# Pair attention of layers 1 to 3: the row maximum is turned before a unit's first scores, the result after its weighing

## The chip, the core and the metric

One kernel runs on one core of a Trainium2 chip. The metric is the device time in microseconds of one execution; lower is better. The program is a whole four-layer perceiver, twelve stages one after the other, in fp32 with some products split into fp16 pairs. The change touches one function, `pair_attention`, which runs three times: the cross attentions of layers 1, 2 and 3.

## The reference, cut to what matters

For each of 16 batches, 64 query rows attend to a context of 1601 keys; the width is 256 in 16 heads of 16. The three stages differ in bias, mask and scale only.

```python
q = split_heads(x @ Wq.T + bq)            # (16, 16, 64, 16)
k = split_heads(ctx @ Wk.T + bk)          # (16, 16, 1601, 16)
v = split_heads(ctx @ Wv.T + bv)
s = where(mask == 0, q @ k.T * scale, -1e9)
out = merge_heads(softmax(s) @ v) @ Wo.T + bo
```

## The kernel before, in words

Two heads make a unit, so that the 2 x 64 query rows of a unit fill 128 partitions; there are 8 units for each of the 16 batches. The keys are cut into four groups: 512, 512, 512 and 65 (13 tiles of 128, the last of 65). For one unit the work is, in order:

- `scores` (line 1556, PE), n = 0 to 3: rough scores of one key group, queries on the partitions, from one third of the fp16 parts (32 rows of 98, or 33 with a mask row). They go to two PSUM buffers in turn, so score n may start only when VectorE has read score n-2.
- `find_top` (L1818, DVE): the maximum over one group, 128x512 or 128x65. Then `join_top` (L1823, DVE): the maximum over the four, negated, which raises the semaphore top_found.
- `place_top` (L1562, PE): that column of 128 maxima is turned into a row by one matmul into `side_ps[96:98, 0:128]`. Then `put_top` (L1752, ScalarE) copies the row into row 96 of `q_parts`, and raises top_placed.
- `weights` (L1571, PE), g = 0 to 3: the exact scores, now with keys on the partitions, with the maximum subtracted by the extra row. Four matmuls for each group (one for the last), into two PSUM buffers in turn. Then `exps` (L1746, ScalarE) takes the exponential to fp32.
- `make_low` (L1534, GpSimd): what the bf16 upper half of the exponentials leaves, as fp16.
- `weigh_high` (L1581, PE): 13 matmuls with the upper halves, and `weigh_low` (L1590, PE): 13 with the rest, into one PSUM buffer. Then `keep_raw` (L1758, ScalarE).

Once for each batch, for the batch before: `share_out` (L1845 and two halves in L1850, DVE) divides by the sums into `mixed`; `turn_result` (L1597, PE) turns `mixed` with two fp32 matmuls into `side_ps[:, 128:256]`, each of which the profile shows as two passes; `put_result` (L1857, DVE) adds the value bias and writes the result.

`do_fill` (L1608 and L1618, PE) computes keys and values of the next batch, 15 pieces, two for each unit but the last; ScalarE rounds a piece to fp16 (L1733, L1739), and VectorE takes what is left (`do_low`, L1831 and L1838). The last batch has no fills.

The order of the work is written out by hand and is the same for every unit; the engines meet at semaphores. I call a step what is done for one value of u. Step u works on three units at once: scores of u+3, weights of u+1, and weighing of u. `place_top` is that of u+2, whose scores were finished in step u-1. Before the change the order in step u is:

- PE: weights 0 and 1; in step 2 turn_result; score 0; weigh_high; fill 2u; weights 2; score 1; weights 3; weigh_low; place_top; score 2; fill 2u+1; score 3.
- ScalarE: exps 0 and 1; rounding of fill 2u; exps 2 and 3; put_top; keep_raw; rounding of fill 2u+1.
- DVE: find_top 0; low part of fill 2u-1; in step 1 share_out; in step 2 put_result; find_top 1; low part of fill 2u; find_top 2 and 3; join_top.
- GpSimd: make_low of u+1, four pieces. SyncE issues the DMAs that lay out queries and keys of the next batch, once for each batch; they wait for the weighing in step 1.

`side_ps` is one PSUM bank for both turns, so the code lets no engine read one half while PE writes the other: the wait for heads_out ahead of place_top in step 2 is for that.

Of the kernel before, what the change touches and what calls it, by code (L numbers as in the profile page):

```python
# [39 lines left out]
UNITS = H // 2  # L40
# [1248 lines left out]
def pair_attention(core, heads, wq, wk, wv, bq, bk, bv, mask=None, scale=None, zero_if_masked=False, split=False):  # L1289
# [16 lines left out]
    with Stage(core, "cross") as s:  # L1306
# [77 lines left out]
        def after(b, u, q, n):  # L1384

            return (b, u + n, q) if u + n < UNITS else (b + 1, u + n - UNITS, 1 - q)
# [14 lines left out]
        with nc.Block() as block:  # L1401
# [148 lines left out]
            def _(pe):  # L1550
# [43 lines left out]
                def turn_result():  # L1594

                    for part in range(2):
                        mm = pe.matmul(side_ps[:, P:2 * P], mixed[:, part, :, :], core.ident[:, :],  # L1597
                                       start=(part == 0), stop=(part == 1))
                    mm.then_inc(mixed_turned, 1)
# [60 lines left out]
                def body(b, q, project, prepare):  # L1660
                    if project and split:
                        pe.wait_ge(ctx_split, NCP * (b + 2))
                    if project and not split:
                        pe.wait_ge(ctx_in, 32 * (b + 1))

                    def do_fill(slot):
                        f = fills[slot]
                        if f is None or not project:
                            return
                        if slot >= 2:  # L1670
                            fill_done(pe, fills[slot - 2], b + 1)
                        fill(*f, 1 - q, fill_ps[slot % 2])

                    for u in range(UNITS):
                        ahead, ahead_2, ahead_3 = (project or u + n < UNITS for n in (1, 2, 3))
                        if u == 5 and project:
                            pe.wait_ge(q_placed, n_q_placed * (b + 2))
                            pe.wait_ge(k_placed, n_placed * (b + 2))
                        if u == 1:
                            pe.wait_ge(k_placed_2, n_placed_2 * (b + 1))  # L1680
                        if u == 0:
                            pe.wait_ge(v_split, NV * (b + 1))
                        if ahead:
                            pe.wait_ge(top_placed, UNITS * b + u + 2)
                            weights(*after(b, u, q, 1), 0)
                            weights(*after(b, u, q, 1), 1)
                        if u == 2:
                            pe.wait_ge(mixed_out, 2 * (b + 1))
                            turn_result()
                        if ahead_3:  # L1690
                            scores(*after(b, u, q, 3), 0)
                        weigh_high(b, u, q)
                        do_fill(2 * u)
                        if ahead:
                            weights(*after(b, u, q, 1), 2)
                        if ahead_3:
                            scores(*after(b, u, q, 3), 1)
                        if ahead:
                            weights(*after(b, u, q, 1), 3)
                        weigh_low(b, u, q)  # L1700
                        if ahead_2:
                            if u == 2:
                                pe.wait_ge(heads_out, b + 1)
                            place_top(*after(b, u, q, 2)[:2])
                        if ahead_3:
                            scores(*after(b, u, q, 3), 2)
                        do_fill(2 * u + 1)
                        if ahead_3:
                            scores(*after(b, u, q, 3), 3)

                pipeline(body)
                pe.wait_ge(mixed_out, 2 * (B + 1))
                turn_result()

            @block.scalar
            def _(act):
# [65 lines left out]
                def body(b, q, project, prepare):  # L1782
                    def do_fill(slot):
                        f = fills[slot]
                        if f and project:
                            if slot == 0:
                                act.wait_ge(k_placed, n_placed * (b + 1))
                                act.wait_ge(k_placed_2, n_placed_2 * (b + 1))
                            high_of_fill(*f, b + 1, 1 - q, fill_ps[slot % 2])

                    for u in range(UNITS):
                        ahead, ahead_2 = (project or u + n < UNITS for n in (1, 2))
                        if ahead:
                            act.wait_ge(mixed_done, UNITS * b + u + 1)
                            exps(*after(b, u, q, 1)[:2], 0)
                            exps(*after(b, u, q, 1)[:2], 1)
                        do_fill(2 * u)
                        if ahead:
                            exps(*after(b, u, q, 1)[:2], 2)
                            exps(*after(b, u, q, 1)[:2], 3)  # L1800
                        if ahead_2:
                            put_top(*after(b, u, q, 2))
                        keep_raw(b, u, q)
                        do_fill(2 * u + 1)
                        if prepare and split:
                            if u == 0:
                                act.wait_ge(ctx_kept[q], 32 * (b // 2 + 1))
                            for n in context_units[u]:
                                context_high(n, b + 2, q)
# [4 lines left out]
            def _(dve):  # L1814
# [109 lines left out]
                def body(b, q, project, prepare):  # L1924
                    def do_low(slot):
                        f = fills[slot]
                        if f and project:
                            low_of_fill(*f, b + 1, 1 - q, fill_ps[slot % 2])

                    for u in range(UNITS):  # L1930
                        ahead_3 = project or u + 3 < UNITS
                        following = after(b, u, q, 3)[:2]
                        if ahead_3:
                            find_top(*following, 0)
                        if u:
                            do_low(2 * u - 1)
                        if u == 1:
                            share_out(b, 1 - q)
                        if u == 2:
                            put_result(b)  # L1940
                        if ahead_3:
                            find_top(*following, 1)
                        do_low(2 * u)
                        if ahead_3:
                            find_top(*following, 2)
                            find_top(*following, 3)
                            join_top(*following)
# [687 lines left out]
```

## Time and profile before

| what | value |
|---|---|
| median of 3 runs | 5531.78 us (5530.22 to 5532.02) |
| profiled execution | 5536.77 us |
| its span, from first to last instruction | 5534.8 us |
| PE busy in the span | 4771.7 us, 86% |
| DVE, ScalarE, GpSimd busy | 57%, 45%, 42% |
| first and last place_top of the three stages | 1417.8 to 2099.1, 2857.8 to 3538.5, 4165.5 to 4846.8 us |

A row of the time line reads: start in us, duration in us, engine, line, operation, output<-inputs, shapes, count; in brackets the idle time of that engine just before it, and the engine that ended it. PEld is PE's load of the stationary operand, which can run beside the matmul before it. Rows with a count above 1 are merged: the duration is that of the whole group. The three stages take a little under 700 us each, of 5534.8.

### The profile page before, as it was taken

The numbers are of one execution on the slowest core, as the hardware profiler recorded it, in microseconds if no ns is written. First come the engines' busy times: TensorE is split into PE (matmuls) and PEld (weight loads), VectorE is DVE, ScalarE is ACT, GpSimd is POOL, SyncE is SP. The second block draws the span as 40 slices with busy tenths as digits, with TensorE's granted clock in tenths as the row PEclk, the third lists the DMA queues.
The fourth block names the chain that finished last, engine by engine and source line by source line (L and its number), as shares of the span: only waits on it lengthen the run. The fifth ranks groups of instructions, "written<-read, shape, count | busy, mean of one in ns | idle before, by whom it ended". The sixth has DMA issues, their size and how long they took to land. (4 is left out here: it accounts for less than half of the span.)

```text
span 5534.8 us, 109977 instructions
## 1 busy us (share of the span) xinstructions
PE 4771.7 (86%) x43448; PEld 3295.6 (60%) x43448; DVE 3142.0 (57%) x6656; ACT 2467.0 (45%) x5263; POOL 2334.5 (42%) x2354
## 2 busy tenths in 40 slices
PE   5788888795899997779979999859979999978898
PEld 3466666684566666646646666535545666667565
DVE  4666666344666664444456666555556666645444
ACT  2454545321556662144436665422225666512454
POOL 1466667400466661033316666413315666600332
PEclk9899999866999996689989999769989999966899
DMA  1433332101334330011033343111114333300110
GB/s 52 155 94 110 94 110 86 35 1 36 84 106 110 102 84 8 3 61 45 30 81 95 97 115 104 29 35 47 42 38 107 102 96 97 82 14 2 54 46 30
DMA packets 233174, 375.88 MB, mean 68 GB/s; under 512 B 82576, under 2 KB 149496, under 8 KB 232506
## 3 DMA queue, kind: packets, MB, share of 16 engines
q1 hardware_dynamic: 232768, 370.26, 23.5%
q8 instruction: 280, 4.59, 0.3%
q14 instruction: 126, 1.03, 0.1%
HBM read 208.73 MB, written 28.54 MB: 43 GB/s over the span
## 5 line engine op out<-in xcount | busy, mean ns | idle before, releaser
L1818 DVE TENSOR_REDUCE cross_top_parts<-cross_score_ps 128x1 f32<-128x512 f32 (+1 forms) x1536 | 863.7, 572 | 665.7 <-PE cross_score_ps L1556 663.5
L1534 POOL TENSOR_TENSOR cross_probs_low<-cross_probs 128x512 f16<-128x512 f32 (+1 forms) x768 | 656.8, 879 | 973.4 <-ACT cross_probs L1746 973.0
L1534 POOL TENSOR_TENSOR cross_probs_low<-x_norm_t 128x512 f16<-128x512 f32 (+1 forms) x768 | 658.3, 878 | 340.5 <-ACT x_norm_t L1746 340.1
L1556 PE MATMUL cross_score_ps<-cross_k_rows,cross_q_parts 33*128 33x512 f16 (+3 forms) x1536 | 521.4, 347 | 37.1 <-DVE cross_top_parts L1818 24.0
L2176 PE MATMUL ffn_up_ps<-ffn_xnt_high,ffn_w_up_high 128*128 128x512 f16 x992 | 390.8, 394 | 149.9 <-POOL ffn_w_up_low L2133 83.6
L1571 PE MATMUL cross_weight_ps<-cross_q_parts,cross_k_rows 98*128 98x128 f16 (+3 forms) x4992 | 493.4, 226 | 15.1 <-DVE cross_v_parts L1838 9.0
L2279 DVE TENSOR_TENSOR ffn_hid_low<-ffn_hid_piece,ffn_hid_high 128x512 f16<-128x512 f32 (+1 forms) x384 | 384.9, 1009 | 198.8 <-ACT ffn_hid_piece L2231 99.4
L1571 PEld LDWEIGHTS cross_weight_ps<-cross_q_parts,cross_k_rows 98*128 98x128 f16 (+3 forms) x4992 | 342.2, 101 | 173.3 <-issue 105.3
L2194 PE MATMUL ffn_out_ps<-ffn_w_down_high,ffn_hid_high 128*128 128x256 f16 (+1 forms) x1536 | 419.7, 273 | 8.2 <-DVE ffn_hid_low L2279 8.2
L1141 DVE TENSOR_REDUCE cross_top_parts<-cross_score_ps 128x1 f32<-128x512 f32 (+1 forms) x512 | 281.7, 572 | 247.0 <-PE cross_score_ps L821 238.1
L2194 PE MATMUL ffn_out_ps<-ffn_w_down_low,ffn_hid_high 128*128 128x256 f16 (+1 forms) x1536 | 418.5, 272 | 0.0
L2194 PE MATMUL ffn_out_ps<-ffn_w_down_high,ffn_hid_low 128*128 128x256 f16 (+1 forms) x1536 | 418.4, 272 | 0.0
L1733 ACT ACTIVATE cross_k_high<-cross_fill_ps,cross_bias_cols 128x512 f16<-128x512 f32 (+1 forms) x384 | 228.0, 596 | 372.9 <-PE cross_fill_ps L1608 372.9
L2176 PE MATMUL ffn_up_ps<-ffn_xnt_low,ffn_w_up_high 128*128 128x512 f16 x992 | 390.0, 393 | 0.0
L1746 ACT ACTIVATE x_norm_t<-cross_weight_ps 128x512 f32<-128x512 f32 (+1 forms) x768 | 352.3, 512 | 83.5 <-PE cross_weight_ps L1571 83.5
L2176 PE MATMUL ffn_up_ps<-ffn_xnt_high,ffn_w_up_low 128*128 128x512 f16 x992 | 389.2, 392 | 0.0
L1746 ACT ACTIVATE cross_probs<-cross_weight_ps 128x512 f32<-128x512 f32 (+1 forms) x768 | 351.0, 511 | 25.0 <-PE cross_weight_ps L1571 24.9
L1739 ACT ACTIVATE cross_v_parts<-cross_fill_ps 128x512 f16<-128x512 f32 (+1 forms) x336 | 190.5, 567 | 369.9 <-PE cross_fill_ps L1618 369.9
L837 PE MATMUL cross_weight_ps<-cross_q_parts,cross_k_rows 128*128 128x128 f16 (+1 forms) x1664 | 247.0, 227 | 122.3 <-POOL cross_ctx_low L774 72.2
L1618 PE MATMUL cross_fill_ps<-cross_w_high,cross_ctx_high 128*128 128x256 f16 (+1 forms) x1248 | 341.7, 274 | 4.4 <-DVE cross_k_low L1831 3.4
L1618 PE MATMUL cross_fill_ps<-cross_w_high,cross_ctx_low 128*128 128x256 f16 (+1 forms) x1248 | 339.9, 272 | 0.0
L1618 PE MATMUL cross_fill_ps<-cross_w_low,cross_ctx_high 128*128 128x256 f16 (+1 forms) x1248 | 339.8, 272 | 0.0
(305 smaller groups left out, 10723.6 us busy)
## 6 DMA issues: line engine op xcount, KB each, us to landing
cross_k_rows<-cross_k_high SPq DMA_DIRECT2D x768, 100.1 KB, 2.2
cross_k_rows<-cross_k_low SPq DMA_DIRECT2D x384, 100.1 KB, 2.2
cross_ctx_high<-kept_ctx_high SPq DMA_DIRECT2D x45, 800.5 KB
cross_ctx_low<-kept_ctx_low SPq DMA_DIRECT2D x45, 800.5 KB
x_res<-in_ctx SPq DMA_DIRECT2D x48, 512.0 KB, 5.5
cross_ctx<-in_ctx_t SPq DMA_DIRECT2D x15, 1601.0 KB, 7.9
kept_ctx_high<-cross_ctx_high SPq DMA_DIRECT2D x16, 800.5 KB, 10.2
kept_ctx_low<-cross_ctx_low SPq DMA_DIRECT2D x16, 800.5 KB, 11.5
```

The lines of the kernel that those rows point to most:

```text
L837: pe.matmul(out, k_rows[b % 2][:, t * P:t * P + m], q_parts[:, u, b, :, :], start=True, stop=False)
L1141: dve.tensor_reduce(top_parts[:, u % 2, n:n + 1], score_ps[n % 2][:, 0:w], AX.X, ALU.max).then_inc(part_found, 1)
L1534: pool.tensor_tensor(probs_low[u % 2][0:m, t0:t0 + k, :], probs[u % 2][0:m, t0:t0 + k, :], upper_half(m, u % 2, t0, t0 + k), ALU.subtract) ...
L1556: pe.matmul(score_ps[n % 2][:, 0:w], q_parts[q][rows, u, :, :], k_rows[q][rows, u, a:a + w], start=True, stop=True).then_inc(scored, 1)
L1571: mm = pe.matmul(weight_ps[g % 2][0:m, (t - t0) * P:(t - t0 + 1) * P], k_rows[q][:, u, t * P:t * P + m], q_parts[q][:, u, :, :], start=Tru ...
L1618: mm = pe.matmul(bank[0:m, (t - t0) * D:(t - t0 + 1) * D], cp[q][:, c, t * P:t * P + m], wp[:, c, D:], start=(c == 0 and j == 0), stop=(c ...
L1733: act.activation(piece_of(k_high, n), bank[:, 0:w], ACT.Identity, bias=bias_cols[:, 1, c2:c2 + 1]).then_inc(k_high_done, 1)
L1746: act.activation(probs[u % 2][0:m, t0:t0 + k, :], weight_ps[g % 2][0:m, 0:k * P], ACT.Exp, scale=1 / KV_SCALE).then_inc(exp_done, 1)
L1818: dve.tensor_reduce(top_parts[:, u % 2, n:n + 1], score_ps[n % 2][:, 0:w], AX.X, ALU.max).then_inc(part_found, 1)
L2176: mm = pe.matmul(bank[0:w, :], wp[:, c, part * hidden + a:part * hidden + a + w], xp[:, c, h * BANK:(h + 1) * BANK], start=(c == 0 and j = ...
L2194: mm = pe.matmul(out_ps[t % 4][:, 0:D], hp[0:w, f, t * P:(t + 1) * P], wp[0:w, f, :], start=(f == 0 and j == 0), stop=(f == NF - 1 and j = ...
L2279: dve.tensor_tensor(hid_low[0:w, f, h * BANK:(h + 1) * BANK], piece, high, ALU.subtract).then_inc(hid_split, 1)
```

## The change

In step u, `place_top` goes from behind weigh_low to between weights 1 and score 0, on ScalarE `put_top` goes from behind exps 3 to behind exps 1, and `turn_result` (step 2) goes from between weights 1 and score 0 to behind weigh_low. `put_result` goes from between find_top 0 and find_top 1 of step 2 to ahead of find_top 0 of step 3. The waits that guard `side_ps` move along: place_top of step 3 waits for heads_out, and turn_result waits for the copied maximum as well.

```diff
@@ tensor, in body, for u in range(UNITS)
                             weights(*after(b, u, q, 1), 0)
                             weights(*after(b, u, q, 1), 1)
-                        if u == 2:
-                            pe.wait_ge(mixed_out, 2 * (b + 1))
-                            turn_result()
+                        if ahead_2:
+                            if u == 3:
+                                pe.wait_ge(heads_out, b + 1)
+                            place_top(*after(b, u, q, 2)[:2])
                         if ahead_3:
                             scores(*after(b, u, q, 3), 0)
                         weigh_high(b, u, q)
...
                         weigh_low(b, u, q)
-                        if ahead_2:
-                            if u == 2:
-                                pe.wait_ge(heads_out, b + 1)
-                            place_top(*after(b, u, q, 2)[:2])
+                        if u == 2:
+                            pe.wait_ge(mixed_out, 2 * (b + 1))
+                            pe.wait_ge(top_placed, UNITS * b + u + 3)
+                            turn_result()
                         if ahead_3:
                             scores(*after(b, u, q, 3), 2)
@@ scalar
                             exps(*after(b, u, q, 1)[:2], 1)
+                        if ahead_2:
+                            put_top(*after(b, u, q, 2))
                         do_fill(2 * u)
                         if ahead:
                             exps(*after(b, u, q, 1)[:2], 2)
                             exps(*after(b, u, q, 1)[:2], 3)
-                        if ahead_2:
-                            put_top(*after(b, u, q, 2))
                         keep_raw(b, u, q)
@@ vector
                         following = after(b, u, q, 3)[:2]
+                        if u == 3:
+                            put_result(b)
                         if ahead_3:
                             find_top(*following, 0)
                         if u:
                             do_low(2 * u - 1)
                         if u == 1:
                             share_out(b, 1 - q)
-                        if u == 2:
-                            put_result(b)
                         if ahead_3:
                             find_top(*following, 1)
```

## Rows read from the trace of the kernel before

**Rows 1.** Windows: one batch of the first stage, and most of its last batch.
```profile
core 0: us, PE busy (x) PEld busy (x) DVE busy (x) ACT busy (x) POOL busy (x), PEclk, DMA share, GB/s
1766.10:1809.00 42.90, 42.23 (x486) 27.65 (x482) 28.84 (x60) 25.93 (x64) 27.40 (x32) 1.00 0.38 103
...
2078.00:2106.00 28.00, 22.73 (x244) 16.11 (x243) 12.10 (x25) 12.37 (x32) 19.30 (x23) 0.54 0.00 1
```

**Rows 2.** Line 1571 (weights): what ended its idle time: us in total, times.
```profile
  ACT cross_q_parts L1752: 10.8, 18
  DVE cross_v_parts L1838: 9.7, 45
```

**Rows 3.** Instructions on the tile side_ps: count, duration min/median/max in ns, first and last start.
```profile
L1562 PE MATMUL cross_side_ps<-cross_ident_down,cross_top_cols x384: 217/217/266, 1417.8 to 4846.8; 128*2 128x128 bf16 x128, 128*1 128x128 bf16 x64
L1752 ACT ACTIVATE cross_q_parts<-cross_side_ps x384: 269/269/271, 1418.0 to 4847.2; 2x128 f16<-2x128 f32 x128, 1x128 f16<-1x128 f32 x64
L1597 PEld LDWEIGHTS cross_side_ps<-ident,cross_mixed x204: 190/192/338, 1439.9 to 4854.6; 128*128 128x128 f32 x102
```

**Rows 4.** Time line, PEld and DVE, from score 1 of step 7 into step 0.
```profile
1770.40 0.09 PEld L1556 LDWEIGHTS cross_score_ps<-cross_k_rows,cross_q_parts 33*128 33x128 f16 x1
...
1771.43 0.41 DVE L1838 TENSOR_TENSOR cross_v_parts<-cross_fill_ps,cross_v_parts 65x256 f16<-65x256 f32 x1
1771.79 0.69 DVE L1818 TENSOR_REDUCE cross_top_parts<-cross_score_ps 128x1 f32<-128x512 f32 x1
...
1771.96 0.46 PEld L1571 LDWEIGHTS cross_weight_ps<-cross_q_parts,cross_k_rows 98*128 98x128 f16 x8 [0.30 <-issue]
1772.53 0.09 PEld L1556 LDWEIGHTS cross_score_ps<-cross_k_rows,cross_q_parts 33*128 33x128 f16 x1
...
1772.64 0.16 DVE L1823 TENSOR_REDUCE cross_top_cols<-cross_top_parts 128x1 bf16<-128x4 f32 x1
```

**Rows 5.** Time line, PEld and DVE, end of step 0 and start of step 1.
```profile
1775.70 0.08 PEld L1562 LDWEIGHTS cross_side_ps<-cross_ident_down,cross_top_cols 128*2 128x2 bf16 x1
1775.85 0.09 PEld L1556 LDWEIGHTS cross_score_ps<-cross_k_rows,cross_q_parts 33*128 33x128 f16 x1
...
1778.07 0.16 DVE L1823 TENSOR_REDUCE cross_top_cols<-cross_top_parts 128x1 bf16<-128x4 f32 x1
...
1778.26 0.09 PEld L1556 LDWEIGHTS cross_score_ps<-cross_k_rows,cross_q_parts 33*128 33x128 f16 x1
```

**Rows 6.** Time line, POOL, DVE and PEld, share_out in step 1 and start of step 2.
```profile
1778.93 2.04 POOL L1534 TENSOR_TENSOR cross_probs_low<-cross_probs 128x512 f16<-128x512 f32 x2 [1.44 <-ACT cross_probs L1746]
...
1780.18 1.06 DVE L1850 TENSOR_TENSOR cross_mixed<-cross_raw,cross_share 64x256 f32<-64x256 f32 x1
...
1782.60 0.45 PEld L1571 LDWEIGHTS cross_weight_ps<-cross_q_parts,cross_k_rows 98*128 98x128 f16 x8
1783.01 0.53 PEld L1597 LDWEIGHTS cross_side_ps<-ident,cross_mixed 128*128 128x128 f32 x4
1783.85 0.09 PEld L1556 LDWEIGHTS cross_score_ps<-cross_k_rows,cross_q_parts 33*128 33x128 f16 x1 [0.31 <-DVE cross_top_parts L1818]
...
1783.96 0.16 DVE L1823 TENSOR_REDUCE cross_top_cols<-cross_top_parts 128x1 bf16<-128x4 f32 x1
```

**Rows 7.** Time line, DVE and PEld, put_result and the starts of steps 3 and 4.
```profile
1785.08 0.28 DVE L1857 TENSOR_TENSOR heads<-cross_side_ps,cross_v_bias 128x128 f32<-128x128 f32 x1
...
1789.01 0.45 PEld L1571 LDWEIGHTS cross_weight_ps<-cross_q_parts,cross_k_rows 98*128 98x128 f16 x8
...
1789.39 0.16 DVE L1823 TENSOR_REDUCE cross_top_cols<-cross_top_parts 128x1 bf16<-128x4 f32 x1
1789.57 0.09 PEld L1556 LDWEIGHTS cross_score_ps<-cross_k_rows,cross_q_parts 33*128 33x128 f16 x1
...
1794.34 0.09 PEld L1556 LDWEIGHTS cross_score_ps<-cross_k_rows,cross_q_parts 33*128 33x128 f16 x1 [0.28 <-DVE cross_top_parts L1818]
...
1794.45 0.16 DVE L1823 TENSOR_REDUCE cross_top_cols<-cross_top_parts 128x1 bf16<-128x4 f32 x1
```

**Rows 8.** Time line, DVE, share_out's first half in the last batch.
```profile
2077.27 2.74 DVE L1850 TENSOR_TENSOR cross_mixed<-cross_raw,cross_share 64x256 f32<-64x256 f32 x1
```

## The prediction

> **What bounds the kernel now.** I first read the windows, to see which engine a batch rests on. A batch of a stage takes 42.9 us, and PE is busy for 42.23 of them at a granted clock of 1.00 [rows 1]. Three stages of 16 batches are touched; 15 of 16 batches prepare the next one, 45 in all, and the last of each stage is shorter, at a clock of 0.54 [rows 1]. So there is next to no idle PE time to win in 45 batches, and whatever makes PE wait for longer is paid in full. What could be won is in the waits for the copied maximum: the weights waited for put_top 18 times for 10.8 us in all [rows 2], 6 times in each last batch and never in the other 45. That is the ceiling of the gain, if nothing else moved.
>
> Next I read the time line of one batch (batch 8 of the first stage), step by step, asking one question: at the moment at which score 0 starts, where place_top is to stand from now on, has DVE already joined the maximum that place_top turns? That maximum belongs to the unit whose score 3 was the last thing PE did in the step before, with only eight weight matmuls in between. The step starts are of two kinds.
>
> Late starts, in steps 0, 2 and 4. In step 0 score 0 is loaded at 1772.53, which is 0.05 us behind the end of find_top 2 (1771.79 + 0.69 = 1772.48) [rows 4]. So score 0 already waits for DVE, and 0.05 us is what the semaphore takes from DVE to PE. join_top ends only at 1772.80, 0.27 us after score 0 was loaded [rows 4]. Step 2 is alike: score 0 at 1783.85, join_top done at 1784.12, 0.27 later [rows 6]; and step 4: 1794.34 and 1794.61, again 0.27 [rows 7].
>
> On-time starts, in steps 1, 3, 5, 6 and 7. In step 1 join_top ends at 1778.23 and score 0 is loaded at 1778.26 [rows 5]; in step 3 it ends at 1789.55 against 1789.57 [rows 7]. That is 0.02 or 0.03 us before score 0, less than the semaphore's 0.05. All batches but the last of each stage show these same offsets to 0.01 us (the first batch of a stage apart, whose step 0 finds the maximum ready).
>
> **The change, part by part.** place_top itself costs PE the same in both places. Behind weigh_low its load stands 0.15 us ahead of that of score 2 [rows 5], and I take 0.15 between it and score 0 as well; 0.15 is saved behind weigh_low, and 0.15 paid ahead of score 0. The bounds are 0.08, the load alone [rows 5], and 0.22, its matmul's full length [rows 3]; 0.15 is measured against the same neighbour, a score. What differs is the wait, and whether the saving arrives.
>
> On-time steps: place_top starts 0.05 behind join_top, hence 0.03 us behind where score 0 stood. Net +0.03 (0.15 saved, 0.15 paid, 0.03 waited). Steps 1, 5, 6 and 7: 4 x 0.03 = 0.12 us for each batch.
>
> Late steps: place_top starts 0.27 + 0.05 = 0.32 us behind where score 0 stood, and score 0 0.15 behind that: +0.47. The 0.15 saved behind weigh_low doesn't help here, since DVE, not PE, set that start. In step 7 the chain runs from score 1 (1770.40) over find_top 1, the low part of a fill (1771.43 to 1771.84) and at once find_top 2 (1771.79) [rows 4]; score 2, which would come earlier, isn't in it, nor is the start of the weights, which wait for that low part (45 waits for L1838 [rows 2]). The same holds in step 3 for step 4. In step 1 DVE works without a break from find_top 0 over share_out to join_top, so there too the late start hangs on score 0 of step 1. Steps 0, 2 and 4: 3 x 0.47 = 1.41 us.
>
> share_out gives some of it back. Its first half started at 1780.18 and ended at 1781.24; GpSimd's pair of make_low ended at 1780.97 [rows 6], so the half ended 0.27 us behind GpSimd, as if it had waited for it. The weights, from which make_low follows, are not held by place_top in the same step, but share_out is (0.03 + 0.15 later against them). If the half's end hangs on GpSimd, it ends 0.18 us less late than its start: -0.18. The bounds are -0.18 and 0 (its end hangs on its start); the row is nearer to the first, since 1.06 us is long for 256 elements. The Trainium skill, "SBUF — State Buffer", in its part on the port pair that DVE and GpSimd share, says that the pair is locked for a whole instruction and the loser fully blocks; by that the term is -0.18, and the row agrees; by a port that is only shared in bandwidth it would be 0, and the sum 8 us higher.
>
> turn_result in step 2. Where it stood it cost nothing: score 0 waited for DVE behind it for 0.31 us [rows 6]. Behind weigh_low it stands in a stretch in which PE is the bound. Its price: from the start of the eight weight loads to the first turn load 0.41 us (1782.60 to 1783.01), the four turn loads 0.53 [rows 6], then 0.11 to a score's load as after weights (1789.01 + 0.45 to 1789.57 [rows 7]), and 0.05 more for the longer fp32 stream; less the 0.56 that weights to score takes without it: 0.54 us. The low end is 0.44, four loads at their spacing of 0.11 with all else hidden; the high end 0.77, four loads of 192 ns [rows 3] one after the other. I take 0.54, since the loads are seen to overlap.
>
> put_result and its wait. place_top of step 3 now waits for heads_out, and put_result stands on DVE behind join_top, so that score 0, weigh_high and all behind them wait for both. join_top ends at 1789.55 [rows 7]; an instruction of DVE that waits for nothing starts some 0.05 before the end of the one ahead of it (1771.84, 1771.79 [rows 4]); put_result takes 0.28 [rows 7]; the semaphore 0.05. So place_top is loaded at 1789.55 - 0.05 + 0.28 + 0.05 = 1789.83 and score 0 at 1789.98, +0.41 against 1789.57. Without the overlap it would be 0.46; were put_result done ahead of join_top, 0.18. Step 3 in all: -0.15 (place_top gone from behind weigh_low in step 2) + 0.54 + 0.41 = +0.80. In step 2 DVE loses 0.28 us of work, but nothing there waited for it: join_top of step 2 follows PE's score 3.
>
> Costed at nothing: put_top on ScalarE, 0.27 us [rows 3], now stands ahead of the rounding of fill 2u, which waits for matmuls that PE issues behind weigh_high; if that cover went, it would cost at most its 0.27 in a step. turn_result's wait for the copied maximum: copied over 2 us earlier. No DMA is moved, and neither SP's nor POOL's order changes; both shift with the steps.
>
> The last batches: the 10.8 us of rows 2 (0.6 for each) can go, but place_top waits for join_top there as well, and turn_result is run at half clock behind weigh_low. I take 0, between -3.6 and +3 us for each.
>
> **Sum.** For each batch 0.12 + 1.41 - 0.18 + 0.80 = 2.15 us; 45 x 2.15 = 97 us. The profiled execution took 5536.8 (span 5534.8 and 2.0 around it), so it would take 5634; the median stands 5.0 lower, so 5531.8 + 97 = 5629. A batch would take 45.05 us in place of 42.9.
>
> **The rivals.** A measurement of this kernel can tell some 0.2% (11 us) from no change.
>
> A, faster. The waits for the copied maximum go and nothing takes their place: -10.8, 5521 us. The mechanism is the long lead between copy and weights, its place the last batch, and the point from which it decides is a join_top that ends 0.05 us or more before score 0's old start, in all steps, with turn_result hidden. Against it: in rows 4, 6 and 7 join_top is up to 0.27 late.
>
> B, slower by less. In the late steps DVE uses the earlier score 2, and the 0.15 comes back: 3 x 0.15 x 45 = 20 us less, 5609. For it: score 2 does move. Against it: find_top 2 began at once behind its predecessor [rows 4].
>
> C, only the turn costs. Maxima are ready in time, and 45 x 0.54 = 24 us is left: 5556. Against it: as A.
>
> D, the turn's loads lie bare: 4 x (0.19 + 0.11) = 1.20 in place of 0.54, 30 us more, 5659. Against it: four loads of 0.19 took 0.53 us together [rows 6]. The Trainium skill, "TensorE: Matmul & The Clock Gate", in its part on packing small matmuls, says that a load overlaps matmuls in flight only where the row group differs, and the turn uses the same rows as its neighbours; by that rule this rival would be the outcome, and the row speaks against it.
>
> E, share_out falls into the next pair of GpSimd and takes 2.74 us, as in the last batch [rows 8], in place of 1.06: 1.68 x 45 = 76 us more, 5705. It decides from the point at which its start slips past 1780.97 (0.8 us); my shift against GpSimd is 0.18.
>
> **How the numbers follow.** Forecast 0.74, A 0.02, B 0.08, C 0.03, D 0.06, E 0.04, and 0.03 for what I don't see (a clock that falls as PE idles more, 42.2 of 45.1 us busy; it was 0.54 at 22.73 of 28.00 [rows 1]). The forecast's own bounds: the turn -4 to +10, share_out up to +8, put_result +2, the last batches -11 to +9. Not all meet, so 5605 to 5655 holds most of the forecast and B, some 8 in 10. Slower: 0.74 + 0.08 + 0.03 + 0.06 + 0.04 = 0.95; same 0.02; faster 0.03.
>
> **What the profile would show.** If right: waits of place_top for top_cols in every step, 0.3 us long in steps 0, 2 and 4; one for heads in step 3 of about 0.25; a batch of 45 us; PE's busy time the same; no waits of weights for put_top; share_out's first half near 0.9 us; turn loads between weigh_low and score 2, 0.54 us. B would show late steps of 0.32, D a turn of 1.2 us, E a half of 2.7. I am wrong if the batch takes 43 us or less, or if the steps that were on time become late.

## The result, and the profile after

The changed kernel takes 5729.5 us in the median (5724.2 to 5733.5, 4 runs) against 5531.9 us before: a ratio of 1.036 (95% interval 1.034 to 1.037), slower by some 198 us. The direction was forecast, the size was not: the forecast was 97 us more, 5629 us, in a range of 5605 to 5655. The profiled execution has a span of 5726.9 us; that of before had 5534.8.

PE is busy for 125 us more, though it issues the same 43448 matmuls. From the page's first part, of the changed kernel:

```profile
span 5726.9 us, 110025 instructions
...
PE 4896.4 (85%) x43448; PEld 3336.5 (58%) x43448; DVE 3132.2 (55%) x6656; ACT 2445.3 (43%) x5263; POOL 2336.7 (41%) x2354
```

More busy time for the same work is the first sign of something that the forecast didn't have. It said that PE's busy time would stay the same.

**The waits.** What ended the idle time ahead of place_top (line 1562) in the changed kernel, in us and times, and then the same for the weights (line 1571). This view adds the idle time of the weight loads (PEld) to that of the matmuls (PE) and lists pieces above 0.15 us alone:

```profile
  DVE cross_top_cols L1824: 196.7, 292
  DVE heads L1858: 24.1, 96
```
```profile
  ACT cross_q_parts L1753: 3.4, 3
```

The matmuls by themselves, in us, times and longest, in the changed kernel and then in the kernel before:

```profile
PE cross_side_ps L1562 <- DVE cross_top_cols L1824: 86.2, 142, 1.0
```
```profile
PE cross_weight_ps L1571 <- ACT cross_q_parts L1752: 4.8, 6, 1.1
```

So place_top waits for the joined maximum some three times a batch, in the late steps, and once a batch for put_result, in step 3; in the on-time steps the wait is too short for the list. The 10.8 us of [rows 2] are 4.8 us of the matmuls and 6.0 of the loads, and 3 of the matmuls' 6 waits stand at the start of a stage and not in its last batch. Those 3 are what is left in the changed kernel: 3.4 us. The 86.2 us of place_top are not all new: they contain what score 0 and the turn of the result used to fill or to wait for at the same place.

**The step starts, one by one.** Time line of PEld and DVE in the changed kernel, batch 7 of the first stage, starts of steps 0 and 1. The first two rows and those of step 1 answer to [rows 4, 5].

```profile
1759.71 0.16 DVE L1824 TENSOR_REDUCE cross_top_cols<-cross_top_parts 128x1 bf16<-128x4 f32 x1
...
1759.92 0.08 PEld L1562 LDWEIGHTS cross_side_ps<-cross_ident_down,cross_top_cols 128*2 128x2 bf16 x1 [0.44 <-DVE cross_top_cols L1824]
1760.07 0.09 PEld L1556 LDWEIGHTS cross_score_ps<-cross_k_rows,cross_q_parts 33*128 33x128 f16 x1
...
1765.46 0.16 DVE L1824 TENSOR_REDUCE cross_top_cols<-cross_top_parts 128x1 bf16<-128x4 f32 x1
...
1765.67 0.08 PEld L1562 LDWEIGHTS cross_side_ps<-cross_ident_down,cross_top_cols 128*2 128x2 bf16 x1
1765.82 0.09 PEld L1556 LDWEIGHTS cross_score_ps<-cross_k_rows,cross_q_parts 33*128 33x128 f16 x1
```

place_top is loaded 0.05 us behind the end of join_top (1759.87 and 1759.92; 1765.62 and 1765.67), and score 0 another 0.15 behind it, as worked out. In step 2 the loads have their longest pause, 1.12 us (the matmuls idle for 0.95 of it), and step 3 waits for put_result:

```profile
1770.00 0.45 PEld L1571 LDWEIGHTS cross_weight_ps<-cross_q_parts,cross_k_rows 98*128 98x128 f16 x8
...
1771.36 0.16 DVE L1824 TENSOR_REDUCE cross_top_cols<-cross_top_parts 128x1 bf16<-128x4 f32 x1
...
1771.57 0.08 PEld L1562 LDWEIGHTS cross_side_ps<-cross_ident_down,cross_top_cols 128*2 128x2 bf16 x1 [1.12 <-DVE cross_top_cols L1824]
...
1777.65 0.16 DVE L1824 TENSOR_REDUCE cross_top_cols<-cross_top_parts 128x1 bf16<-128x4 f32 x1
1777.72 0.28 DVE L1858 TENSOR_TENSOR heads<-cross_side_ps,cross_v_bias 128x128 f32<-128x128 f32 x1
...
1778.06 0.08 PEld L1562 LDWEIGHTS cross_side_ps<-cross_ident_down,cross_top_cols 128*2 128x2 bf16 x1 [0.33 <-DVE heads L1858]
1778.20 0.09 PEld L1556 LDWEIGHTS cross_score_ps<-cross_k_rows,cross_q_parts 33*128 33x128 f16 x1
```

The late steps 0 and 4 stand between them. Row of step 4:

```profile
1783.31 0.08 PEld L1562 LDWEIGHTS cross_side_ps<-cross_ident_down,cross_top_cols 128*2 128x2 bf16 x1 [0.75 <-DVE cross_top_cols L1824]
```

**The same stretch at two clocks.** A useful ruler is the stretch from the load of score 0 in one step to that in the next: PE does the same work in each of the 45 passes. In the kernel before, the passes of a stretch agree to 0.02 us, but for three at the cold start of a stage and some from step 7 to 0 that are up to 0.09 longer. In the changed kernel three of the eight stretches have two lengths. Windows of it over four such passes, two of step 0 to 1 and two of step 4 to 5:

```profile
core 0: us, PE busy (x) PEld busy (x) DVE busy (x) ACT busy (x) POOL busy (x), PEclk, DMA share, GB/s
1760.07:1765.82 5.75, 5.75 (x57) 3.08 (x56) 3.02 (x6) 3.31 (x9) 3.43 (x4) 1.00 0.03 7
1854.67:1862.01 7.34, 7.34 (x58) 3.53 (x57) 3.02 (x6) 3.14 (x9) 3.43 (x4) 0.77 0.03 7
1783.45:1790.86 7.41, 7.41 (x69) 5.28 (x68) 3.15 (x7) 2.64 (x8) 3.27 (x4) 0.77 0.52 121
1879.62:1885.40 5.78, 5.78 (x69) 4.26 (x69) 3.16 (x7) 2.62 (x8) 3.27 (x4) 1.00 0.41 97
```

The long pass has the same instructions, PE is busy in all of it, no other engine does notably more, and the granted clock is 0.77 in place of 1.00. The third of these passes, cut where the clock changes, shows its two levels, 2.4 and 1.2 GHz:

```profile
1783.45:1783.88 0.43, 0.43 (x5) 0.20 (x5) 0.00 (x0) 0.41 (x2) 0.43 (x1) 1.00 0.74 164
1783.88:1787.29 3.41, 3.41 (x28) 2.67 (x28) 0.88 (x2) 0.17 (x2) 1.44 (x2) 0.50 0.30 71
1787.29:1790.86 3.57, 3.57 (x42) 2.41 (x39) 2.27 (x5) 2.06 (x6) 1.39 (x2) 1.00 0.70 164
```

It fell 0.6 us behind the 0.75 us pause of the loads shown above. Within the 45 batches the clock fell 64 times, each time between 0.5 us ahead of and 1.3 us behind the load of score 0 in step 0, 2 or 4 (11, 28 and 25 times), and never in the kernel before. Such a fall costs about 1.6 us. All stretches in us (differences of score 0's load times; passes over 0.5 us above the short ones are counted as long):

| stretch, score 0 of step | before | forecast | after, short passes | after, long passes |
|---|---|---|---|---|
| 0 to 1 | 5.72 | 5.75 | 5.75 | 14 |
| 1 to 2 | 5.60 | 5.89 | 5.90 | 0 |
| 2 to 3 | 5.71 | 6.51 | 6.48 | 28 |
| 3 to 4 | 4.78 | 5.25 | 5.25 | 0 |
| 4 to 5 | 5.74 | 5.77 | 5.77 | 25 |
| 5 to 6 | 5.74 | 5.77 | 5.77 | 0 |
| 6 to 7 | 5.74 | 5.77 | 5.77 | 0 |
| 7 to 0 | 3.84 | 4.31 | 4.27 | 0 |
| batch | 42.88 | 45.02 | 44.96 | |

So the short passes make 45 x 2.08 = 94 us, and what lies above them 114 us, of which 6 were there before: 108 us from the clock. Together 202 us; the last batches of the three stages gave back 1.5 in all, and outside the three stages, where nothing was changed, the profiled execution was some 8 us faster than that of before: that makes the 192 us between the two spans.

### The profile page after: what moved, and what is told of

Read it like the earlier page. It is cut to its first block and busy times, and to the rows that moved or that the text cites. A ratio compares the mean times of both kernels' runs of the same rounds, so it can differ in the third digit from the quotient of the medians.

```text
span 5726.9 us, 110025 instructions
## 1 busy us (share of the span) xinstructions
PE 4896.4 (85%) x43448; PEld 3336.5 (58%) x43448; DVE 3132.2 (55%) x6656; ACT 2445.3 (43%) x5263; POOL 2336.7 (41%) x2354
## 5 line engine op out<-in xcount | busy, mean ns | idle before, releaser
L1556 PE MATMUL cross_score_ps<-cross_k_rows,cross_q_parts 33*128 33x512 f16 (+3 forms) x1536 | 539.2, 354 | 16.5 <-DVE cross_top_parts L1819 14.5
L1571 PE MATMUL cross_weight_ps<-cross_q_parts,cross_k_rows 98*128 98x128 f16 (+3 forms) x4992 | 505.0, 230 | 12.8 <-DVE cross_v_parts L1839 7.3
L1618 PE MATMUL cross_fill_ps<-cross_w_high,cross_ctx_high 128*128 128x256 f16 (+1 forms) x1248 | 356.0, 285 | 3.8 <-DVE cross_k_low L1832 2.8
L1618 PE MATMUL cross_fill_ps<-cross_w_low,cross_ctx_high 128*128 128x256 f16 (+1 forms) x1248 | 354.4, 284 | 0.0
L1618 PE MATMUL cross_fill_ps<-cross_w_high,cross_ctx_low 128*128 128x256 f16 (+1 forms) x1248 | 353.9, 284 | 0.0
```

What stands on the lines that cost most here:

```text
L1556: pe.matmul(score_ps[n % 2][:, 0:w], q_parts[q][rows, u, :, :], k_rows[q][rows, u, a:a + w], start=True, stop=True).then_inc(scored, 1)
L1571: mm = pe.matmul(weight_ps[g % 2][0:m, (t - t0) * P:(t - t0 + 1) * P], k_rows[q][:, u, t * P:t * P + m], q_parts[q][:, u, :, :], start=Tru ...
L1618: mm = pe.matmul(bank[0:m, (t - t0) * D:(t - t0 + 1) * D], cp[q][:, c, t * P:t * P + m], wp[:, c, D:], start=(c == 0 and j == 0), stop=(c ...
```

## The experiments

Two theories had to be told apart, with a third beside them. CLOCK: PE's new waits let the clock fall behind them. WAIT: the long passes are a wait on something, and the clock goes with it. ORDER: the place of the narrow turns in the stream brings the clock down, idle or not. The times below are medians of 4 to 9 runs; the kernel before took 5530.6 beside fill_wait, on_time_only, max_only and put_early, 5533.1 beside share_low_late, and 5531.7 beside the others.

**fill_wait: some of the wait filled with repeated work.** Against the changed kernel:

```diff
-                def weights(b, u, q, g):
+                def weights(b, u, q, g, times=1):
...
-                    for t in range(t0, t0 + k):
+                    for t in list(range(t0, t0 + k)) * times:
...
-                            weights(*after(b, u, q, 1), 1)
+                            weights(*after(b, u, q, 1), 1, 2 if u in (0, 2, 4) else 1)
```

> The changed kernel with the four matmuls of weights 1 issued twice in steps 0, 2 and 4 (0.22 us more work for PE, inside the wait of place_top of 0.32 us). Theory CLOCK (half of the loss is TensorE's clock falling to half behind the late starts, because PE does nothing there): the granted clock stays at 1.00 in the 45 batches, a batch takes 45.0 us, the kernel about 5630 us, 100 less than the changed kernel although PE does more. Rival WAIT (the 1.6 us that some steps lose are a wait on another engine, and the clock only goes with it): as the changed kernel, 5730 us or up to 30 more. Rival ORDER (the clock falls because of where the narrow turn matmul stands in the stream): the clock falls as often as before, 5730.

5696.4 us (ratio to before 1.030, 1.029 to 1.032): 33 us faster than the changed kernel with 576 matmuls more. The short passes are the same to 0.01 us, so the repeated work itself is hidden; the long passes fell from 14, 28 and 25 to 3, 24 and 13, the 3 being those of the cold start. CLOCK had 5630, so its number was missed. The direction speaks for it all the same, against WAIT and ORDER; what stayed is where most idle time stayed, in step 2 (a pause of 1.12 us between loads, of which this fills 0.22).

**fill_all: most of the wait filled.** Against the changed kernel, with the same `times` argument:

```diff
-                            weights(*after(b, u, q, 1), 1)
+                            weights(*after(b, u, q, 1), 1, {0: 2, 2: 5, 4: 3}.get(u, 1))
```

> The changed kernel with the matmuls of weights 1 issued 2, 5 and 3 times in steps 0, 2 and 4: 0.22, 0.89 and 0.45 us of repeated work, against waits of place_top of 0.32, 1.0 and 0.5 us. fill_wait, with 0.22 us in each, left 13 long passes of the stretch from step 4 and 24 of that from step 2. CLOCK: what is left falls away with the idle time: fewer than 10 of the 90 passes are long, the batch stays at 45.0 us, and the kernel takes 5630 to 5645 us with 1.1 us a batch of matmuls more than the changed kernel of 5729. If idle time is not what lets the clock fall, the long passes stay at some 24 and 13 and the time at 5696 or above.

5637.5 us (1.019, 1.018 to 1.021), 92 us faster than the changed kernel. Time line of fill_all at the start of step 2, then windows over the stretch from 2 to 3 and that from 4 to 5:

```profile
1797.09 1.34 PEld L1571 LDWEIGHTS cross_weight_ps<-cross_q_parts,cross_k_rows 98*128 98x128 f16 x24
1798.66 0.08 PEld L1562 LDWEIGHTS cross_side_ps<-cross_ident_down,cross_top_cols 128*2 128x2 bf16 x1 [0.23 <-DVE cross_top_cols L1824]
```
```profile
1798.81:1805.29 6.48, 6.33 (x61) 3.53 (x60) 3.51 (x8) 3.09 (x8) 2.93 (x4) 1.00 0.85 283
1810.54:1816.32 5.78, 5.78 (x69) 4.26 (x69) 3.15 (x7) 2.74 (x8) 3.26 (x4) 1.00 0.42 99
```

24 weight loads stand where 8 did, place_top is loaded as long behind join_top as ever, and its wait is 0.23 us in place of 1.12. Of the 90 passes from 2 to 3 and from 4 to 5 none is long; of those from 0 to 1, 6 are, 3 more than the cold starts. The batch takes 44.96 us. That is the forecast's own batch, with the clock that it had assumed.

**wait_alone: nothing moved, one wait added.** Against the kernel before:

```diff
                             turn_result()
+                        if ahead_2:
+                            pe.wait_ge(top_found, UNITS * b + u + 3)
                         if ahead_3:
                             scores(*after(b, u, q, 3), 0)
```

> The kernel before, its order untouched, with one wait more: PE waits for the joined maximum (top_found) ahead of score 0 in every step. Nothing is moved. By the offsets of the trace it costs 0.32 us in steps 0, 2 and 4 and 0.03 in the others, less up to 0.03 of share_out: 1.1 us a batch, 50 us, 5580. CLOCK: the same idle time as in the changed kernel stands ahead of steps 0, 2 and 4, so the clock falls there as well, 20 to 60 long passes of 1.6 us: 5610 to 5680. ORDER (the clock falls because of where the turns stand): no long passes, 5580.

5618.7 us (1.016, 1.014 to 1.017), as CLOCK had it (5610 to 5680). The batch's short passes sum up to 43.97 us (+1.09, expected 1.1), and there are long passes with place_top and turn_result where they always stood: 7 from 0 to 1 beside the cold starts, 8 from 2 to 3, 13 from 4 to 5. Time line at the start of step 4, windows over the stretch behind it, and over another pass of the same stretch:

```profile
1805.23 0.45 PEld L1571 LDWEIGHTS cross_weight_ps<-cross_q_parts,cross_k_rows 98*128 98x128 f16 x8
1806.27 0.09 PEld L1556 LDWEIGHTS cross_score_ps<-cross_k_rows,cross_q_parts 33*128 33x128 f16 x1 [0.59 <-DVE cross_top_cols L1825]
```
```profile
1806.27:1813.68 7.41, 7.40 (x68) 5.29 (x68) 3.15 (x7) 2.89 (x9) 3.43 (x4) 0.77 0.63 148
1851.88:1857.65 5.77, 5.77 (x68) 4.25 (x68) 3.15 (x7) 2.87 (x9) 3.43 (x4) 1.00 0.55 131
```

ORDER is out as the sole cause: added waits alone, put into the old order, bring the clock down.

**on_time_only: the maximum early only where it is ready.** Against the kernel before (the same condition on ScalarE's put_top):

```diff
+                        if ahead_2 and u in (1, 3, 5, 6, 7):
+                            place_top(*after(b, u, q, 2)[:2])
                         if u == 2:
...
-                        if ahead_2:
+                        if ahead_2 and u not in (1, 3, 5, 6, 7):
```

> The kernel before with place_top and put_top early in steps 1, 3, 5, 6 and 7 alone, where join_top is ready; steps 0 and 4 and 2, the turn and put_result as before. CLOCK: no late start gets longer, so the granted clock stays at 1.00. Costs by the forecast's prices: 0.18 us in each of the stretches 0 to 1, 2 to 3 and 4 to 5 (two turns of a maximum in them), 0.03 in two more, nothing where DVE sets the start: 0.6 us a batch, 27 us, 5559 us. ORDER: the narrow matmul stands early in five steps of eight, so the clock falls in some of them too: 5590 or more.

5544.3 us (1.0025, 1.0015 to 1.0036), and no long pass beside the cold starts: five of eight maxima moved, and the clock never fell. The batch costs 0.36 us where 0.6 was expected. From 0 to 1, 2 to 3 and 4 to 5 it is 0.17 to 0.18, as priced; the stretch from 1 to 2 got 0.17 shorter, from share_out, which the expectation had left out.

**max_only: the maximum early in all steps but step 2.** As on_time_only, with (0, 1, 3, 4, 5, 6, 7).

> The kernel before with place_top and put_top early in all steps but step 2; the turn and put_result stay in step 2 as before. Forecast's prices: +0.47 for steps 0 and 4, +0.18 for step 3, -0.18 for share_out in step 1, 0.03 in four more: 1.05 us a batch, 47 us. CLOCK: falls of 1.6 us follow the starts of steps 0 and 4, as they did in the changed kernel (some 38 in all, 60 us), and none follows that of step 2: 5580 without falls, 5640 with them. WAIT: 5580 and no 1.6 us steps if those belong to the turn.

5621.7 us (1.018, 1.016 to 1.019). Short passes: 43.89 us a batch, +1.01 (expected 1.05). Long passes: 8 from 0 to 1 beside the cold starts and 18 from 4 to 5, 26 where the changed kernel has 36, and none from 2 to 3. They follow the two late starts that the kernel kept, and left with the third.

**step_2_only: the turn of the result, with one early maximum.** The changed kernel with place_top and put_top in their old places except in step 2.

> The changed kernel with place_top and put_top back in their old places in all steps but step 2; turn_result behind weigh_low of step 2 and put_result at the head of step 3 stay. Forecast's prices: +0.47 at the start of step 2; -0.15 + 0.54 from step 2 to step 3, so that stretch takes 6.10 us; no wait for heads_out; all else as before: 0.86 us a batch, 39 us, 5570. CLOCK: long passes only from step 2 to step 3, up to 28 of them, 5570 to 5620. If the turn costs its loads laid bare (1.20 us) the stretch takes 6.8.

5648.4 us (1.022, 1.020 to 1.023). The stretch from 2 to 3 takes 6.11 us in its short passes (expected 6.10), the start of step 2 comes 0.47 later (6.07 against 5.60), and all else is as before: 43.75 a batch, +0.87. So turn_result costs 6.11 - 5.71 + 0.15 = 0.55 us behind weigh_low, the 0.15 being that of the place_top gone from there (forecast 0.54, rival D 1.20). The time was missed by 28 us, through the clock again. 27 passes are long, and by 2.7 us in the mean, more than the 1.6 of the other stretches. Windows over three passes from 2 to 3:

```profile
1759.28:1765.39 6.11, 6.11 (x60) 3.44 (x60) 3.35 (x8) 2.29 (x6) 2.88 (x4) 1.00 0.75 245
1803.09:1810.63 7.54, 7.54 (x60) 4.00 (x59) 3.34 (x8) 2.29 (x6) 2.83 (x4) 0.79 0.71 229
1711.20:1721.63 10.43, 10.43 (x60) 4.96 (x59) 3.34 (x8) 2.52 (x6) 2.84 (x4) 0.54 0.89 256
```

The third stayed low for nearly all of it.

**put_early: put_result ahead of join_top.** Against the changed kernel:

```diff
-                        if u == 3:
-                            put_result(b)
                         if ahead_3:
                             find_top(*following, 0)
...
                             find_top(*following, 2)
+                        if u == 2:
+                            put_result(b)
+                        if ahead_3:
                             find_top(*following, 3)
```

> The changed kernel with put_result on DVE between find_top 2 and find_top 3 of step 2, so that it is done before join_top. If the wait of place_top for heads_out costs step 3 what it was forecast to (0.23 us against a step whose place_top waits for join_top alone), the stretch from score 0 of step 2 to score 0 of step 3 goes from 6.47 to 6.24 us and the kernel is 10 us faster than the changed one; if place_top waits for join_top as long anyway, nothing moves. CLOCK: the falls may come at other places; up to 20 us either way.

5779.6 us (1.045, 1.043 to 1.046): 50 us slower than the changed kernel, where 10 faster or 20 either way was expected. The short passes from 2 to 3 did get shorter, 6.37 against 6.48, half of the 0.23 expected. place_top of step 3 waits for two semaphores. Its load carries the wait for put_result; the wait for the joined maximum stands in a semaphore instruction of its own ahead of it (in this pass from 1587.00 to 1587.06). Time line of such a pass at the start of step 3:

```profile
1586.81 0.16 DVE L1824 TENSOR_REDUCE cross_top_cols<-cross_top_parts 128x1 bf16<-128x4 f32 x1
...
1587.08 0.08 PEld L1562 LDWEIGHTS cross_side_ps<-cross_ident_down,cross_top_cols 128*2 128x2 bf16 x1 [0.19 <-issue]
```

join_top is done at 1586.97 and place_top loaded at 1587.08, 0.11 later and not 0.05, and the idle time ahead of it is put down to no other engine. In the changed kernel the signal that comes last is that of put_result, which the load itself waits for, and there the load stands 0.05 behind it. And the clock fell more: 40 of 45 passes from 2 to 3 are long and 38 from 4 to 5, though the batch of short passes is 0.07 us shorter than in the changed kernel. In all these runs falls beside the cold starts came only with added waits, but how many they bring doesn't follow from their length alone.

**share_late: DVE's long step taken apart.** The step starts had shown that DVE's share_out sets the start of step 2 in the kernel before. Against it:

```diff
-                        if u == 2:
+                        if u == 6:
                             pe.wait_ge(mixed_out, 2 * (b + 1))
                             turn_result()
...
-                            if u == 2:
+                            if u == 6:
                                 pe.wait_ge(heads_out, b + 1)
...
-                        if u == 1:
+                        if u == 5:
                             share_out(b, 1 - q)
-                        if u == 2:
+                        if u == 6:
                             put_result(b)
```

> The kernel before with share_out in step 5, turn_result and put_result in step 6 in place of steps 1, 2 and 2; nothing else is moved. Step 1 then has no 1.7 us of DVE work that holds score 3 and the start of step 2, and the turn of 0.5 us stands in a stretch where PE is the bound. If DVE was what set step 2's start: the stretch from step 1 to 2 goes from 5.60 to about 4.9 us and that from step 6 to 7 or 5 to 6 grows by 0.5; net -0.2 to -0.5 us a batch, 10 to 25 us faster than the kernel before. If GpSimd or the fill's low part takes DVE's place there, no change.

5500.7 us (0.9946, 0.9933 to 0.9960): faster than both kernels, by 31 and 229 us. The stretch from 1 to 2 went from 5.60 to 4.77 us, that from 5 to 6 from 5.74 to 6.24; a batch takes 0.34 less, 15 us in all. The rest was not expected: the last batches, from score 0 of step 0 to the last put_result, take 30.9, 27.9 and 30.9 us in place of 34.8 each. There share_out's first half takes even longer than the 2.74 us of [rows 8], 6.6 us in two of the three, but no score waits behind it any more. Time line of share_late at the start of step 6, where the turn now stands between weights and score 0:

```profile
1800.05 0.45 PEld L1571 LDWEIGHTS cross_weight_ps<-cross_q_parts,cross_k_rows 98*128 98x128 f16 x8
1800.45 0.53 PEld L1597 LDWEIGHTS cross_side_ps<-ident,cross_mixed 128*128 128x128 f32 x4
1801.10 0.09 PEld L1556 LDWEIGHTS cross_score_ps<-cross_k_rows,cross_q_parts 33*128 33x128 f16 x1
```

Score 0 waits for nobody here, and stands 1.05 us behind the start of the weights in place of 0.56: the turn costs 0.49 us behind weights, where nothing hides it.

**share_low_late: one piece of DVE work later.** Against share_late:

```diff
-                        do_low(2 * u)
+                        if u != 3:
+                            do_low(2 * u)
                         if ahead_3:
                             find_top(*following, 2)
+                        if u == 3:
+                            do_low(2 * u)
+                        if ahead_3:
                             find_top(*following, 3)
```

> share_late with the low part of fill 6 behind find_top 2 in step 3, in place of ahead of it. In the kernel before find_top 2 of step 3 began as soon as that low part was done, and score 0 of step 4 waited for it (0.17 us behind where PE could have loaded it). If that is what sets the start of step 4, the stretch from step 3 to 4 goes from 4.77 to 4.60 us: 7 to 8 us faster than share_late, some 5493. If the piece's low part is then late for fill 8, that stretch or the next grows again and nothing is won.

5497.3 us (0.9937, 0.9923 to 0.9950). The stretch from 3 to 4 went from 4.77 to 4.60 us, as expected, and the 45 passes of all stretches are 6 us shorter in sum; the last batch of the second stage took 30.9 us where share_late had 27.9. The whole kernel's gain over share_late, 3 us between the medians, can't be told from none.

## Why the prediction was wrong

Point by point, by its own steps.

- **On-time steps, 0.03 us each**: measured 0.03 in all four stretches.
- **Late steps, 0.47 us each, with the 0.15 not given back**: measured 0.47 from 3 to 4, 0.43 from 7 to 0, and 0.47 at step 2 (step_2_only, where share_out isn't shifted). B is out: its late steps would have been 0.32.
- **share_out, -0.18 us**: the start of step 2 came 0.30 later, not 0.47. In the changed kernel its first half took 0.89 us in place of 1.06 [rows 6] and ended at 1768.63, 0.27 behind the end of GpSimd's pair (1766.32 + 2.04), exactly the distance of before:

```profile
1766.32 2.04 POOL L1534 TENSOR_TENSOR cross_probs_low<-cross_probs 128x512 f16<-128x512 f32 x2 [1.29 <-ACT cross_probs L1747]
...
1767.74 0.89 DVE L1851 TENSOR_TENSOR cross_mixed<-cross_raw,cross_share 64x256 f32<-64x256 f32 x1
```

  The same distance twice speaks for the rule weighed there, that DVE waits until GpSimd is done; E, a collision with the next pair, did not come.
- **turn_result, 0.54 us**: 0.55 in step_2_only. Rows of the changed kernel, the four loads and score 2 behind them:

```profile
1774.78 0.52 PEld L1597 LDWEIGHTS cross_side_ps<-ident,cross_mixed 128*128 128x128 f32 x4
1775.42 0.09 PEld L1556 LDWEIGHTS cross_score_ps<-cross_k_rows,cross_q_parts 33*128 33x128 f16 x1
```

  Four loads of 192 ns in 0.52 us, and 0.55 us in all with their four matmuls: they overlap, and D is out. By the rule of the Trainium skill, "TensorE: Matmul & The Clock Gate", in its part on packing small matmuls, that loads overlap matmuls only with another row group, they would have lain bare; here the measurement decides against it.
- **put_result's wait, +0.41 at the start of step 3**: place_top was loaded at 1778.06 and join_top done at 1777.81, 0.25 apart (forecast 0.28). The stretch from 2 to 3, 6.48 against 6.51, bears out the sum.
- **The last batches, 0**: -0.8, -0.2 and -0.6 us, of a range of -3.6 to +3. The waits for put_top there were smaller than the prediction read them: its 10.8 us add loads and matmuls and take in the starts of the stages, so rival A's ceiling was set too high.
- **The length of the waits, 0.3 us in steps 0, 2 and 4**: the pauses of the loads ahead of place_top are 0.44, 1.12 and 0.75 us, and the matmuls idle for 0.27, 0.95 and 0.57. The 0.32 is what the wait adds behind score 0's old start. The idle time that stood there already, 0.31 in step 2 [rows 6] and 0.28 in step 4 [rows 7], lies in the same pause, and in step 2 so does the place of the turn that was taken away. The time came out right without that, the idle time did not.
- **The step that failed: that PE stays at a clock of 1.00.** All prices were taken at the granted clock of 1.00 that rows 1 show, and the chance that it falls "as PE idles more" was put at 0.03, without a price. That is where 108 of the 202 us come from. Three things stand for it, and each could have gone the other way: the long passes have the same work, a full PE and a clock of 0.77; the same added waits in the old order bring them too (wait_alone, 28 of them); and repeated work in the idle time takes them away (fill_all, 92 us faster with 28 more matmuls a batch). The price was at hand in the trace of before: the first pass from 0 to 1 of each stage is 1.9 us longer than the others. What misled me was the row that I weighed it by: a batch at clock 0.54 with PE busy in 81% of it [rows 1], against 94% in the forecast. A mean over a batch says nothing of 0.95 us of idle matmuls in one place.

The Trainium skill, "TensorE: Matmul & The Clock Gate", in its part on a second failure mode, describes a kernel in which short idle pieces between groups of matmuls make the clock go up and down. The trace agrees: the clock goes down to 1.2 GHz and up again 64 times within the 45 batches, and never in those of the kernel before.

What stays open: how many falls a given idle time brings. put_early had no more idle time than the changed kernel and more falls, and in the changed kernel the same 1.12 us of step 2 were followed by a long pass 28 times and by a short one 17 times. Nor does the length of one piece decide: the matmuls idle for 0.25 us ahead of score 0 of step 4 in on_time_only, without a fall, and for 0.26 at step 0 in wait_alone, with 7. No run here tells what decides between them.

## What to carry to other kernels

Ahead of moving an instruction earlier on the engine that bounds the kernel, compare when its input is done with when its new neighbour starts now, step by step: here the two were 0.03 us apart in five steps and 0.27 us the wrong way in three, and those offsets gave the new batch to 0.1 us. Then price every new wait of TensorE twice, as time and as a chance that the clock falls behind it, for the second can be the larger part, and look for that at the whole idle piece and not at what the change adds to it. And where a fixed order leaves one engine with a heavy step, look for a lighter step for its work first: that gave 31 us where the change cost 198.

## What the runs showed of the hardware that was not expected

- Matmuls that do nothing useful can make a kernel faster: 1344 repeated ones took the changed kernel from 5729 to 5638 us.
- Where a TensorE load waits for two semaphores, one wait stands in an instruction of its own. The load came 0.11 us behind the last signal when that instruction waited for it (put_early), and 0.05 when the load itself did (the changed kernel).
- A long pass at a granted clock of 0.77 costs 1.6 us in both stretches shown (5.75 to 7.34, 5.78 to 7.41); where the clock stayed down longer it was 4.3 us (10.43 against 6.11).
